# MLP activation of a Mamba-plus-SDF kernel: VectorE takes both PSUM banks of the second half in depths 2 and 6, in place of one bank in depths 2, 4 and 6

## The chip, the cores and the metric

The program runs on one NeuronCore of a Trainium2 chip. The metric is the device time of one execution in microseconds (us). All data is fp32.

## The reference

The kernel computes two layers. The first is a group norm followed by a Mamba block (a scan over 16384 tokens, 16 states) with a residual. The second, which the change touches, is a group norm, a small network of 1x1 convolutions that gives 16 features per pixel, and then a four-layer MLP that is evaluated at 128 depths per pixel:

```python
feat = jnp.broadcast_to(f[:, :, None, :, :], (B, 16, D, D, D))
feat = jnp.concatenate([feat, pts], axis=1).reshape(B, 17, -1)
h = _lrelu(_conv1x1(feat, mw1, mb1))   # 17 -> 32
h = _lrelu(_conv1x1(h, mw2, mb2))      # 32 -> 32, the second activation
h = _lrelu(_conv1x1(h, mw3, mb3))      # 32 -> 16
sdf = jax.nn.sigmoid(_conv1x1(h, mw4, mb4))
```

`_lrelu(x)` is `x` where `x >= 0` and `0.01 x` elsewhere. With B = 4 and D = 128 the MLP sees 4 x 128 x 128 x 128 points.

## The kernel before

The order of the work is written out by hand: each engine has its own program, and semaphores tie them together. The first two thirds of the time are layer 0 (the Mamba block). The rest is layer 1, 128 tiles (`layer1(n)`, n from 0 to 127), each with a loop over 8 depths (k from 0 to 7). A depth of a tile is 32 channels x 16 groups of 512 points, held as 128 partitions x 4 x 512.

For one depth the MLP goes over the engines as follows.

- VectorE, `leaky1` (L1288): the first activation, one instruction over 128x2048 into the buffer `t1`, two depths ahead of the matmuls.
- TensorE, `mm2` (L715): the second layer's matmuls into `m2_ps`, four PSUM banks, of which there is one copy only. Half 0 fills banks 0 and 1, half 1 banks 2 and 3; in the profile the two halves are one group of 32 rows.
- ScalarE, `leaky2` (L999): the second activation from PSUM into `t2`, one Prelu with bias for half 0 and one for half 1, each 128x1024.
- TensorE, `mm3` (L728, 16 rows), one depth behind `mm2`, into `m3_ps`; ScalarE, `leaky3` (L1005), the third activation; TensorE, `mm4` (L738, 8 rows) once for two depths, placed after `mm2` and `mm3` of depths 1, 3, 5 and 7; ScalarE, `sdf` (L1010), once per tile in front of depth 4; VectorE, `sdf` (L1305), which adds the residual.

On TensorE the order within a depth k is `mm2` of k, half 0 and half 1, then `mm3` of k - 1, then `mm4` where there is one. As `m2_ps` has one copy, half 0 of the next depth waits until half 0 of this one has been read, and half 1 likewise. On ScalarE the order is `leaky2` half 0, `leaky2` half 1, `leaky3` of k - 1. On VectorE it is `leaky1` of k + 2, then VectorE's part of depth k.

That part exists in the depths in `SHARED`, which are 2, 4 and 6. There ScalarE's half 1 covers bank 2 alone (128x512), and VectorE makes bank 3 in two instructions: a bias addition from PSUM into `t2` (`TENSOR_SCALAR`, L1296, signals `s_hb`) and in place `max(0.01 v, v)` (`SCALAR_TENSOR_TENSOR`, L1298, signals `s_hv`). The next depth's `mm2` half 1 waits for `s_hb` too, and `mm3` of this depth for `s_hv`.

Beside this, in three of four tiles up to tile 111, the features of later tiles are made: `first_layer` and `second_layer` (matmuls L667 and L675; ScalarE L954 and L959) stand in depth 0, `third_layer` (L680) in depth 4, and in the fourth tile `spread_g` (VectorE, L1279 and L1280, two of 128x512) in front of `leaky1` of depth 5.

Of the kernel before, what the change touches and what calls it, by code (L numbers as in the profile page):

```python
# [6 lines left out]
ALU = mybir.AluOpType  # L7
ACT = mybir.ActivationFunctionType
# [13 lines left out]
GQ = 4  # L22
NG = 8
DEPTHS = P // NG
SHARED = (2, 4, 6)
SLOPE = 0.01
EPS = 1e-5

# [7 lines left out]
def mamba_sdf_kernel(nc, x, w_in_t, conv_w_t, conv_b, ln_w, ln_b, w_cd_t, w_dt_t, a_log,  # L36
# [8 lines left out]
    with ExitStack() as ctx:  # L45
        def sb(name, shape, dt=F32):
            return ctx.enter_context(nc.sbuf_tensor(name, shape, dt))

        def sem(name):
            return ctx.enter_context(nc.semaphore(name))  # L50
# [42 lines left out]
        b2t = sb("b2t", [P, P])  # L93
# [33 lines left out]
        def over(k, n):  # L127
            return arena[:, k * L:(k + n) * L]

        def halves(k):  # L130
# [23 lines left out]
        t2 = [over(16 + 4 * i, 4).rearrange("p (k l) -> p k l", k=GQ) for i in range(4)]  # L154
# [11 lines left out]
        m2_ps, m3_ps = ps[:, 0:4, :], ps[:, 4:6, :]  # L166
# [29 lines left out]
        s_f2, s_f2l = sem("s_f2"), sem("s_f2_leaky")  # L196
        s_gp, s_g = sem("s_g_product"), sem("s_g")
        s_l1, s_m2 = sem("s_h1"), sem("s_mm2")
        s_t2, s_m3 = sem("s_h2"), sem("s_mm3")
        s_hb, s_hv = sem("s_h2_biased_by_vector"), sem("s_h2_by_vector")  # L200
        s_t3, s_m4 = sem("s_h3"), sem("s_mm4")
        s_sg, s_ob, s_out = sem("s_sdf"), sem("s_out_ready"), [sem("s_out_stored0"), sem("s_out_stored1")]
# [2 lines left out]
                     s_f1: 2, s_f2: 1, s_gp: 1, s_m2: 2 * NG, s_m3: NG, s_m4: NG // 2}  # L205
        act_counts = {s_sq: 1, s_lv: 1, s_rs: 1, s_c3: 1, s_sz: 2, s_u: 2, s_rows: 1, s_btc: 1,
                      s_del: 1, s_dut: 1, s_dga: 1, s_dA: 2 * UNITS, s_car: UNITS // 2, s_f1l: 2, s_f2l: 1,
                      s_t2: 2 * NG, s_t3: NG, s_sg: 1}
        pool_counts = {s_du: 1, s_dg: 2, s_ch: UNITS}
        dve_counts = {s_xn: 1, s_scan: 2 * UNITS, s_sk: 2, s_yg: 2, s_res: 1, s_st1: 1,  # L210
                      s_g: 1, s_l1: NG, s_hb: len(SHARED), s_hv: len(SHARED), s_ob: 1}

# [39 lines left out]
        def point(n, k):  # L252

            return NG * (n % DEPTHS) + k

        def images(phase):

            return slice(0, B - 1) if phase == 0 else slice(B - 1, B)
# [149 lines left out]
        def _(pe):  # L408
# [297 lines left out]
            def mm2(t, k):  # L706
                pe.wait_ge(s_l1, t * NG + (k + 1))
                for half in range(2):

                    pe.wait_ge(s_t2, t * (2 * NG) + (2 * k + half - 1))  # L710
                    if half == 1 and k - 1 in SHARED:
                        pe.wait_ge(s_hb, t * len(SHARED) + SHARED.index(k - 1) + 1)
                    for j in (2 * half, 2 * half + 1):
                        for q in range(GQ):
                            m = mm(m2_ps[32 * q:32 * q + 32, j, :], w2s[32 * j:32 * j + 32, :],  # L715
                                   t1[k % 4][32 * j:32 * j + 32, q, :], start=True, stop=True)
                    m.then_inc(s_m2, 1)

            def mm3(t, k):
                pe.wait_ge(s_t2, t * (2 * NG) + (2 * k + 2))  # L720
                if k in SHARED:
                    pe.wait_ge(s_hv, t * len(SHARED) + SHARED.index(k) + 1)
                pe.wait_ge(s_t3, t * NG + k)
                if t == 1 and k == 0:
                    pe.wait_ge(s_yg, 2 * NT + 2)
                for r in range(2):
                    for j in range(4):
                        m = mm(m3_ps[32 * j:32 * j + 32, r, :], m3[64 * r:64 * r + 64, :],  # L728
                               t2[k % 4][64 * r:64 * r + 64, j, :], start=True, stop=True)
                m.then_inc(s_m3, 1)  # L730
# [50 lines left out]
            for n in range(NT):  # L781
                layer1(n)
            mm3(NT, NG - 1)
            for v in (2, 3):
                mm4(NT, v)
# [3 lines left out]
        def _(act):  # L789
            A = nc.scalar.activation  # L790
# [14 lines left out]
            def group_rstd1(phase, at):  # L805
                n = images(phase)
                act.wait_ge(s_gv1, phase + 1)
                A(lnv1[:, n], at, ACT.Ln, bias=epsc[:, :]).then_inc(s_lnv1, 1)
                act.wait_ge(s_lnv1, phase + 1)
                A(gr1[:, n], lnv1[:, n], ACT.Exp, scale=-0.5).then_inc(s_gr1, 1)  # L810
# [139 lines left out]
            def first_layer(f, pair):  # L950
                b = (f - 1) // (T // 4)
                act.wait_ge(s_f1, 2 * f + pair + 1)
                act.wait_ge(s_f2, f)
                A(f1[pair], first_ps(f, pair), ACT.Prelu, bias=b1r[:, b:b + 1], alpha=SLOPE).then_inc(s_f1l, 1)  # L954

            def second_layer(f):
                act.wait_ge(s_f2, f + 1)
                act.wait_ge(s_gp, f)
                A(f2, first_ps(f, 0), ACT.Prelu, bias=bs2[:, :], alpha=SLOPE).then_inc(s_f2l, 1)  # L959
# [32 lines left out]
            def leaky2(t, n, k, half):  # L992
                act.wait_ge(s_m2, t * (2 * NG) + (2 * k + half + 1))
                if half == 0:
                    act.wait_ge(s_m3, t * NG + (k - 3))
                    if t == 1 and k == 2:
                        act.wait_ge(s_ch, UNITS * (NT + 1))
                last, bias = 3 if half == 1 and k in SHARED else 2 * half + 2, point(n, k)
                A(t2[k % 4][:, 2 * half:last, :], m2_ps[:, 2 * half:last, :], ACT.Prelu, bias=b2t[:, bias:bias + 1], alpha=SLOPE).then_inc(s_t2, 1)  # L999

            def leaky3(t, k):
                act.wait_ge(s_m3, t * NG + (k + 1))

                act.wait_ge(s_m4, (t - 1) * (NG // 2) + 2 * (k // 4) + 2)
                A(t3[k], m3_ps, ACT.Prelu, bias=bm3[:, :], alpha=SLOPE).then_inc(s_t3, 1)  # L1005

            def sdf(t):
                act.wait_ge(s_m4, t * (NG // 2) + NG // 2)
                act.wait_ge(s_ob, t)
                A(sg, m4_ps, ACT.Sigmoid, bias=bm4[:, :]).then_inc(s_sg, 1)  # L1010

            def layer1(n):
                t, first, ahead = n + 1, n == 0, n // 4 + GQ < NT // 4
                f, part = n // 4 + GQ + 1, n % 4
                for k in range(NG):
                    if k == 4 and not first:
                        sdf(t - 1)
                    if n == 1 and k == 4:
                        group_rstd1(1, f_ps[:, 0:1])
                    leaky2(t, n, k, 0)  # L1020
                    leaky2(t, n, k, 1)
                    if k >= 1:
                        leaky3(t, k - 1)
                    elif not first:
                        leaky3(t - 1, NG - 1)
                    if ahead:
                        if k == (4 if first else 0) and part < 2:
                            first_layer(f, part)
                        if k == 0 and part == 2:
                            second_layer(f)  # L1030
# [8 lines left out]
            for n in range(NT):  # L1039
                layer1(n)  # L1040
# [65 lines left out]
        def _(dve):  # L1106
            V = nc.vector
# [174 lines left out]
            def leaky1(n, k):  # L1282
                t, s = n + 1, n // DEPTHS
                dve.wait_ge(s_m2, t * (2 * NG) + 2 * (k - 3))
                if n % DEPTHS == 0 and k == 0:
                    dve.wait_ge(s_g, GQ * (s + 1) + 1)
                i = point(n, k)
                V.scalar_tensor_tensor(out=t1[k % 4].rearrange("p q l -> p (q l)"), in0=g[s % 2], scalar=neg_p[:, i:i + 1], in1=gs_[s % 2],  # L1288
                                       op0=ALU.max, op1=ALU.add).then_inc(s_l1, 1)

            def leaky2(t, k):
                n, i = t * len(SHARED) + SHARED.index(k) + 1, point(t - 1, k)
                dve.wait_ge(s_m2, t * (2 * NG) + 2 * k + 2)
                dve.wait_ge(s_m3, t * NG + (k - 3))
                v = t2[k % 4][:, 3, :]
                V.tensor_scalar(v, m2_ps[:, 3, :], b2t[:, i:i + 1], None, ALU.add).then_inc(s_hb, 1)  # L1296
                dve.wait_ge(s_hb, n)
                V.scalar_tensor_tensor(out=v, in0=v, scalar=SLOPE, in1=v, op0=ALU.mult, op1=ALU.max).then_inc(s_hv, 1)  # L1298

# [133 lines left out]
```

## Time and profile before

| | |
|---|---|
| median of 3 runs | 9186.32 us (9183.76 to 9192.8) |
| the profiled execution, its span | 9187.9 us |
| mean granted TensorE clock | 0.990 |
| busy over the span: PE, DVE, ACT, POOL | 8745.0, 8546.7, 8034.0, 5790.0 us |
| first and last `sdf` on ScalarE (L1010), 128 of them | 6001.1 and 9183.9 us from the start |

The profiled execution is 1.6 us longer than the median. Between the first and the last `sdf` lie 127 tiles, 25.06 us each on average; that is the stretch in which the change works. PE is TensorE's matmuls, DVE is VectorE, ACT is ScalarE. A busy PE is not a PE at its peak: matmuls on different rows of the array run beside each other, and a group that waits in its middle shows as a longer group.

### The profile page before, as it was taken

How to read it: one execution, taken by the hardware profiler on the slowest of the kernel's cores; microseconds unless marked ns; L12 is line 12 of the kernel's file. 1: busy time of each engine (PE TensorE's matmuls, PEld its weight loads, DVE VectorE, ACT ScalarE, POOL GpSimd, SP SyncE). 2: the span in 40 equal slices, each digit the busy share in tenths (PEclk: the TensorE clock that was granted, in tenths of full speed). 3: DMA queues.
4: the chain of work that ended last, by engine and by line, in shares of the span. 5: the costliest groups of instructions: out<-in, count | busy, mean ns of one | idle time of the engine just before them, and what ended most of it. 6: DMA issues, size and time to landing. Idle time of an engine off the chain costs nothing. (4 is left out here: it accounts for less than half of the span.)

```text
span 9187.9 us, 446057 instructions
## 1 busy us (share of the span) xinstructions
PE 8745.0 (95%) x199698; PEld 3699.9 (40%) x199698; DVE 8546.7 (93%) x7166; ACT 8034.0 (87%) x12789; POOL 5790.0 (63%) x2582
## 2 busy tenths in 40 slices
PE   7999999999999999999999999899999999999999
PEld 4555555555555555555555555422222222222221
DVE  7999999999999999999999999889999999999998
ACT  6888888888887888888888888799999999999999
POOL 6999999999999999999999999800000000000000
PEclk9999999999999999999999999999999999999999
DMA  3333333333333333333333333211101101111100
GB/s 118 98 97 89 84 84 88 96 96 93 85 86 82 96 96 97 87 86 81 84 86 85 86 87 84 83 34 34 34 32 33 38 32 32 34 34 32 34 23 19
DMA packets 394196, 638.79 MB, mean 70 GB/s; under 512 B 97872, under 2 KB 98610, under 8 KB 391778
## 3 DMA queue, kind: packets, MB, share of 16 engines
q1 hardware_dynamic: 389184, 608.56, 23.7%
q8 instruction: 1577, 25.84, 1.2%
q14 instruction: 329, 2.70, 0.1%
q10 hardware_dynamic: 2498, 1.00, 0.0%
q0 software_dynamic: 608, 0.70, 0.0%
HBM read 270.13 MB, written 71.30 MB: 37 GB/s over the span
## 5 line engine op out<-in xcount | busy, mean ns | idle before, releaser
L1216 DVE TENSOR_TENSOR_SCAN arena<-arena,carried,ps 128x512 f32<-128x512 f32 x3968 | 4758.8, 1259 | 278.8 <-PE ps L533 259.8
L1057 POOL TENSOR_TENSOR arena<-arena 128x1024 f32<-128x1024 f32 x2048 | 4818.4, 2430 | 100.1 <-PE ps L544 42.4
L891 ACT ACTIVATE arena<-arena,a_neg 128x512 f32<-128x512 f32 x4096 | 2662.5, 710 | 10.9 <-DVE arena L1216 4.1
L533 PE MATMUL ps<-arena 64*32 64x128 f32 x131072 | 2307.7, 275 | 62.0 <-DVE arena L1216 40.7
L1288 DVE SCALAR_TENSOR_TENSOR arena<-arena,neg_p 128x2048 f32<-128x2048 f32 x1024 | 2360.1, 2345 | 0.7 <-ACT arena L964 0.7
L533 PEld LDWEIGHTS ps<-arena 64*32 64x32 f32 x131072 | 1850.5, 106 | 1189.5 <-DVE arena L1216 674.8
L999 ACT ACTIVATE arena<-ps,b2t 128x1024 f32<-128x1024 f32 (+1 forms) x2048 | 2042.3, 1067 | 139.1 <-PE ps L715 136.1
L715 PE MATMUL ps<-arena,w2s 32*32 32x512 f32 x32768 | 1443.0, 601 | 103.0 <-ACT arena L999 86.3
L1005 ACT ACTIVATE arena<-ps,bm 128x1024 f32<-128x1024 f32 x1024 | 1184.5, 1157 | 2.4 <-PE ps L728 2.4
L728 PE MATMUL ps<-arena,m 64*32 64x512 f32 x16384 | 1135.6, 601 | 4.2 <-ACT arena L1005 0.9
L544 PE MATMUL ps<-arena,sel 128*32 128x512 f32 x8192 | 1013.0, 613 | 61.1 <-POOL arena L1057 55.8
L476 PE MATMUL ps<-xnf,w_conv 128*128 128x512 f32 x2048 | 984.7, 613 | 5.6 <-issue 3.2
L715 PEld LDWEIGHTS ps<-arena,w2s 32*32 32x32 f32 x32768 | 335.6, 103 | 1155.6 <-issue 550.9
L1074 POOL TENSOR_TENSOR arena<-dmask,b_t 128x1024 f32<-128x1024 f32 x384 | 754.8, 1966 | 57.8 <-ACT b_t L860 57.8
L881 ACT ACTIVATE arena<-dmask,b_t 128x64 f32<-128x64 f32 x2048 | 503.9, 341 | 103.8 <-PE ps L533 100.7
L728 PEld LDWEIGHTS ps<-arena,m 64*32 64x32 f32 x16384 | 220.5, 104 | 885.8 <-issue 885.7
L738 PE MATMUL ps<-arena,m 128*32 128x512 f32 x4096 | 546.1, 605 | 1.3 <-ACT arena L1005 1.3
L476 PEld LDWEIGHTS ps<-xnf,w_conv 128*128 128x128 f32 x2048 | 357.9, 189 | 393.2 <-issue 389.1
L1296 DVE TENSOR_SCALAR arena<-ps,b2t 128x512 f32<-128x512 f32 x384 | 286.7, 747 | 242.5 <-PE ps L715 240.1
L873 ACT ACTIVATE arena<-ps 128x1024 f32<-128x1024 f32 x128 | 131.3, 1026 | 435.5 <-PE ps L517 435.5
L544 PEld LDWEIGHTS ps<-arena,sel 128*32 128x32 f32 x8192 | 221.6, 111 | 501.2 <-issue 401.3
L895 ACT ACTIVATE carried<-arena 128x4 f32<-128x4 f32 x1023 | 202.0, 197 | 225.6 <-DVE arena L1216 222.4
(141 smaller groups left out, 5849.8 us busy)
## 6 DMA issues: line engine op xcount, KB each, us to landing
arena<-arena SPq DMA_DIRECT2D x4096, 64.0 KB, 2.4
arena<-c_d SPq DMA_DIRECT2D x1024, 128.0 KB, 3.1
xr<-in_x SPq DMA_DIRECT2D x128, 256.0 KB, 3.3
x_d<-xr SPq DMA_DIRECT2D x128, 256.0 KB, 3.3
xs<-x_d SPq DMA_DIRECT2D x128, 256.0 KB, 4.1
xr<-x_d SPq DMA_DIRECT2D x128, 256.0 KB, 3.6
out<-arena SPq DMA_DIRECT2D x128, 256.0 KB, 2.4
xs<-in_x SPq DMA_DIRECT2D x96, 256.0 KB, 3.3
```

The source lines that it names most:

```text
L476: m = mm(pp[:, h, :], w_conv[:, k, h, :], xn[:, k:k + L], start=k == 0, stop=not first and k == TAPS - 1)
L533: k = mm(dst, du_t[i % 2][64 * r:64 * r + 64, c, 32 * e:32 * e + 32], diag[gp][64 * r:64 * r + 64, c, j, :], start=True, stop=True)
L544: m = mm(y_ps[32 * q:32 * q + 32, :], sel[:, :], hc[(4 * k + q) % CR][:, gi, :], start=k % 2 == 0 and gi == 0, stop=k % 2 == 1 and gi == 1)
L715: m = mm(m2_ps[32 * q:32 * q + 32, j, :], w2s[32 * j:32 * j + 32, :], t1[k % 4][32 * j:32 * j + 32, q, :], start=True, stop=True)
L728: m = mm(m3_ps[32 * j:32 * j + 32, r, :], m3[64 * r:64 * r + 64, :], t2[k % 4][64 * r:64 * r + 64, j, :], start=True, stop=True)
L891: A(dA[(UNITS * t + m) % DR][:, gi, :], drep[:, e, :], ACT.Exp, scale=a_neg[:, e, 2 * gp + gi:2 * gp + gi + 1]).then_inc(s_dA, 1)
L999: A(t2[k % 4][:, 2 * half:last, :], m2_ps[:, 2 * half:last, :], ACT.Prelu, bias=b2t[:, bias:bias + 1], alpha=SLOPE).then_inc(s_t2, 1)
L1005: A(t3[k], m3_ps, ACT.Prelu, bias=bm3[:, :], alpha=SLOPE).then_inc(s_t3, 1)
L1057: nc.gpsimd.tensor_tensor(hc[m % CR], H[:, m % HR, :, :], crep[:, 2 * gp:2 * gp + 2, :], ALU.mult).then_inc(s_ch, 1)
L1074: d = nc.gpsimd.tensor_tensor(dst, one, col, ALU.mult)
L1216: V.tensor_tensor_scan(H[:, m % HR, gi, :], dA[(UNITS * t + m) % DR][:, gi, :], dbu[m % 2].rearrange("p (l g) -> p g l", g=2)[:, gi, :], 0 ...
L1288: V.scalar_tensor_tensor(out=t1[k % 4].rearrange("p q l -> p (q l)"), in0=g[s % 2], scalar=neg_p[:, i:i + 1], in1=gs_[s % 2], op0=ALU.max, ...
```

## The change

`SHARED` becomes (2, 6). In these depths ScalarE makes half 0 alone and VectorE both banks of half 1, 128x1024 in each of its two instructions. In the other six depths, 4 now among them, ScalarE makes both halves, 128x1024 each. ScalarE's signal is split into one semaphore per half, so that what waits for half 1 waits either for ScalarE or for VectorE, by the depth.

```diff
-SHARED = (2, 4, 6)
+SHARED = (2, 6)
+OWN = tuple(k for k in range(NG) if k not in SHARED)
...
             def mm2(t, k):
...
-                    pe.wait_ge(s_t2, t * (2 * NG) + (2 * k + half - 1))
-                    if half == 1 and k - 1 in SHARED:
+                    if half == 0:
+                        pe.wait_ge(s_ta, t * NG + k)
+                    elif k - 1 in SHARED:
                         pe.wait_ge(s_hb, t * len(SHARED) + SHARED.index(k - 1) + 1)
+                    else:
+                        pe.wait_ge(s_tb, t * len(OWN) + own_until(k - 1))
...
             def mm3(t, k):
-                pe.wait_ge(s_t2, t * (2 * NG) + (2 * k + 2))
+                pe.wait_ge(s_ta, t * NG + k + 1)
                 if k in SHARED:
                     pe.wait_ge(s_hv, t * len(SHARED) + SHARED.index(k) + 1)
+                else:
+                    pe.wait_ge(s_tb, t * len(OWN) + own_until(k))
...
             def leaky2(t, n, k, half):
...
-                last, bias = 3 if half == 1 and k in SHARED else 2 * half + 2, point(n, k)
-                A(t2[k % 4][:, 2 * half:last, :], m2_ps[:, 2 * half:last, :], ACT.Prelu, bias=b2t[:, bias:bias + 1], alpha=SLOPE).then_inc(s_t2, 1)
+                bias, done = point(n, k), s_tb if half else s_ta
+                A(t2[k % 4][:, 2 * half:2 * half + 2, :], m2_ps[:, 2 * half:2 * half + 2, :], ACT.Prelu, bias=b2t[:, bias:bias + 1], alpha=SLOPE).then_inc(done, 1)
...
                     leaky2(t, n, k, 0)
-                    leaky2(t, n, k, 1)
+                    if k not in SHARED:
+                        leaky2(t, n, k, 1)
...
-                v = t2[k % 4][:, 3, :]
-                V.tensor_scalar(v, m2_ps[:, 3, :], b2t[:, i:i + 1], None, ALU.add).then_inc(s_hb, 1)
+                v = t2[k % 4][:, 2:4, :]
+                V.tensor_scalar(v, m2_ps[:, 2:4, :], b2t[:, i:i + 1], None, ALU.add).then_inc(s_hb, 1)
```

The rows below are the programs' own order, in a tile of the steady part. L1009, L1015 and L1020 of the new file are L999, L1005 and L1010 of the old; L1299, L1307, L1309 and L1316 are L1288, L1296, L1298 and L1305; L723, L738 and L748 are L715, L728 and L738; L685 is L680.

First ScalarE, from `leaky2` of depth 2 to `leaky3` behind depth 5 (a row with x2 is both halves of a depth). Before:

```order
L999 ACTIVATE arena<-ps,b2t 128x1024
L999 ACTIVATE arena<-ps,b2t 128x512
L1005 ACTIVATE arena<-ps,bm 128x1024
L999 ACTIVATE arena<-ps,b2t 128x1024 x2
L1005 ACTIVATE arena<-ps,bm 128x1024
L1010 ACTIVATE arena<-ps,bm 128x512
L999 ACTIVATE arena<-ps,b2t 128x1024
L999 ACTIVATE arena<-ps,b2t 128x512
L1005 ACTIVATE arena<-ps,bm 128x1024
L999 ACTIVATE arena<-ps,b2t 128x1024 x2
L1005 ACTIVATE arena<-ps,bm 128x1024
```

The same stretch of the changed kernel:

```order
L1009 ACTIVATE arena<-ps,b2t 128x1024
L1015 ACTIVATE arena<-ps,bm 128x1024
L1009 ACTIVATE arena<-ps,b2t 128x1024 x2
L1015 ACTIVATE arena<-ps,bm 128x1024
L1020 ACTIVATE arena<-ps,bm 128x512
L1009 ACTIVATE arena<-ps,b2t 128x1024 x2
L1015 ACTIVATE arena<-ps,bm 128x1024
L1009 ACTIVATE arena<-ps,b2t 128x1024 x2
L1015 ACTIVATE arena<-ps,bm 128x1024
```

The 512-wide instruction of depth 2 is gone, and that of depth 4 is 1024 wide.

Then TensorE from half 1 of depth 5's `mm2` on, in a tile whose `third_layer` stands in depth 4 (half 0 of that `mm2` is in front, `mm3` is that of depth 4), with what each first matmul waits for. Before:

```order
L715 MATMUL ps<-arena,w2s 32x512 [waits s_h2_biased_by_vector,s_h2]
L715 MATMUL ps<-arena,w2s 32x512 x7
L728 MATMUL ps<-arena,m 32x512 [waits s_h3,s_h2_by_vector,s_h2]
L728 MATMUL ps<-arena,m 32x512 x7
L738 MATMUL ps<-arena,m 32x512 [waits s_sdf,s_h3]
```

and the changed kernel:

```order
L723 MATMUL ps<-arena,w2s 32x512 [waits s_h2_half1]
L723 MATMUL ps<-arena,w2s 32x512 x7
L738 MATMUL ps<-arena,m 32x512 [waits s_h3,s_h2_half1,s_h2_half0]
L738 MATMUL ps<-arena,m 32x512 x7
L748 MATMUL ps<-arena,m 32x512 [waits s_sdf,s_h3]
```

Behind depth 4 TensorE no longer waits for VectorE, and waits for ScalarE's second half instead.

Last VectorE, in a tile without `spread_g`, from `leaky1` of depth 4 (the last of the first row) on. Before:

```order
L1288 SCALAR_TENSOR_TENSOR arena<-arena,neg_p 128x2048 x4
L1296 TENSOR_SCALAR arena<-ps,b2t 128x512
L1298 SCALAR_TENSOR_TENSOR arena<-arena 128x512
L1288 SCALAR_TENSOR_TENSOR arena<-arena,neg_p 128x2048 x2
L1296 TENSOR_SCALAR arena<-ps,b2t 128x512
L1298 SCALAR_TENSOR_TENSOR arena<-arena 128x512
L1288 SCALAR_TENSOR_TENSOR arena<-arena,neg_p 128x2048
L1305 TENSOR_TENSOR arena<-arena,xr 128x512
```

and the changed kernel:

```order
L1299 SCALAR_TENSOR_TENSOR arena<-arena,neg_p 128x2048 x4
L1307 TENSOR_SCALAR arena<-ps,b2t 128x1024
L1309 SCALAR_TENSOR_TENSOR arena<-arena 128x1024
L1299 SCALAR_TENSOR_TENSOR arena<-arena,neg_p 128x2048 x3
L1316 TENSOR_TENSOR arena<-arena,xr 128x512
```

The pair of depth 4 is gone, and that of depth 2 is twice as wide; that of depth 6, which follows, too.

## Rows read from the trace of the kernel before

**Rows 1.** Busy time by stretch: us; busy us (instructions) by engine; clock, DMA.

```profile
core 0: us, PE busy (x) PEld busy (x) DVE busy (x) ACT busy (x) POOL busy (x), PEclk, DMA share, GB/s
...
6200.00:9100.00 2900.00, 2817.08 (x48481) 598.17 (x48476) 2676.54 (x1788) 2789.63 (x2969) 0.00 (x0) 1.00 0.10 32
```

**Rows 2.** Groups by line, 6200 to 9100 us: busy, mean ns | idle before, releasers.

```profile
L1288 DVE SCALAR_TENSOR_TENSOR arena<-arena,neg_p 128x2048 f32<-128x2048 f32 x925 | 2130.6, 2344 | 0.0
L999 ACT ACTIVATE arena<-ps,b2t 128x1024 f32<-128x1024 f32 x1504 | 1646.1, 1147 | 110.4 <-PE ps L715 107.7
L715 PE MATMUL ps<-arena,w2s 32*32 32x512 f32 x29605 | 1301.2, 599 | 80.2 <-ACT arena L999 72.5 <-DVE arena L1296 6.1
...
L1296 DVE TENSOR_SCALAR arena<-ps,b2t 128x512 f32<-128x512 f32 x348 | 259.8, 746 | 211.6 <-PE ps L715 209.4
...
L1298 DVE SCALAR_TENSOR_TENSOR arena<-arena 128x512 f32<-128x512 f32 x347 | 240.0, 692 | 11.9
```

**Rows 3.** Timeline, PE, a tile without features: start, us, engine, line.

```profile
9085.91 1.16 PE L715 MATMUL ps<-arena,w2s 32*32 32x512 f32 x32
...
9088.36 1.58 PE L715 MATMUL ps<-arena,w2s 32*32 32x512 f32 x32 [0.24 <-ACT arena L999]
9089.95 1.09 PE L728 MATMUL ps<-arena,m 64*32 64x512 f32 x16
...
9091.97 1.16 PE L715 MATMUL ps<-arena,w2s 32*32 32x512 f32 x32
...
9094.55 1.58 PE L715 MATMUL ps<-arena,w2s 32*32 32x512 f32 x32 [0.36 <-ACT arena L999]
...
9106.66 2.00 PE L715 MATMUL ps<-arena,w2s 32*32 32x512 f32 x32 [0.24 <-ACT arena L999]
```

**Rows 4.** Timeline, ACT, the same tile: depths 6 and 0, each with the row behind.

```profile
9099.34 1.69 ACT L999 ACTIVATE arena<-ps,b2t 128x1024 f32<-128x1024 f32 x2 [0.34 <-PE ps L715]
9100.93 1.12 ACT L1005 ACTIVATE arena<-ps,bm 128x1024 f32<-128x1024 f32 x1
...
9105.40 2.12 ACT L999 ACTIVATE arena<-ps,b2t 128x1024 f32<-128x1024 f32 x2 [0.34 <-PE ps L715]
9107.41 1.12 ACT L1005 ACTIVATE arena<-ps,bm 128x1024 f32<-128x1024 f32 x1
```

**Rows 5.** Timeline, DVE, the same tile: its part of depth 2.

```profile
9087.27 0.75 DVE L1296 TENSOR_SCALAR arena<-ps,b2t 128x512 f32<-128x512 f32 x1 [1.68 <-PE ps L715]
9088.05 0.69 DVE L1298 SCALAR_TENSOR_TENSOR arena<-arena 128x512 f32<-128x512 f32 x1
9088.66 4.61 DVE L1288 SCALAR_TENSOR_TENSOR arena<-arena,neg_p 128x2048 f32<-128x2048 f32 x2
```

**Rows 6.** Groups by line, VectorE, 0 to 120 us (setup), both 1024 wide.

```profile
L1116 DVE TENSOR_TENSOR w_conv<-arena 128x1024 f32<-128x1024 f32 x1 | 1.2, 1220 | 5.6 <-issue 5.6
...
L1138 DVE TENSOR_SCALAR w_conv<-w_conv,lnw 128x1024 f32<-128x1024 f32 x1 | 0.7, 743 | 0.0
```

**Rows 7.** Timeline, PE, a tile with `spread_g` (depths 6, 7), the next (2, 3).

```profile
7569.99 1.16 PE L715 MATMUL ps<-arena,w2s 32*32 32x512 f32 x32
...
7573.77 1.09 PE L715 MATMUL ps<-arena,w2s 32*32 32x512 f32 x16 [0.23 <-DVE arena L1296]
7574.79 1.09 PE L728 MATMUL ps<-arena,m 64*32 64x512 f32 x16
...
7583.29 1.57 PE L715 MATMUL ps<-arena,w2s 32*32 32x512 f32 x32
...
7585.89 1.56 PE L715 MATMUL ps<-arena,w2s 32*32 32x512 f32 x32
7587.45 1.09 PE L728 MATMUL ps<-arena,m 64*32 64x512 f32 x16
```

**Rows 8.** Timeline, DVE, the same two tiles: its parts of depths 6 and 2.

```profile
7572.88 0.74 DVE L1296 TENSOR_SCALAR arena<-ps,b2t 128x512 f32<-128x512 f32 x1
...
7584.97 0.75 DVE L1296 TENSOR_SCALAR arena<-ps,b2t 128x512 f32<-128x512 f32 x1 [1.57 <-PE ps L715]
```

More of the change, by code:

```diff
@@ L198, in mamba_sdf_kernel @@
         s_l1, s_m2 = sem("s_h1"), sem("s_mm2")
-        s_t2, s_m3 = sem("s_h2"), sem("s_mm3")
+        s_ta, s_tb, s_m3 = sem("s_h2_half0"), sem("s_h2_half1"), sem("s_mm3")
         s_hb, s_hv = sem("s_h2_biased_by_vector"), sem("s_h2_by_vector")
@@ L207, in mamba_sdf_kernel @@
                       s_del: 1, s_dut: 1, s_dga: 1, s_dA: 2 * UNITS, s_car: UNITS // 2, s_f1l: 2, s_f2l: 1,
-                      s_t2: 2 * NG, s_t3: NG, s_sg: 1}
+                      s_ta: NG, s_tb: len(OWN), s_t3: NG, s_sg: 1}
         pool_counts = {s_du: 1, s_dg: 2, s_ch: UNITS}
@@ L254, in point, with own_until @@
             return NG * (n % DEPTHS) + k
+        def own_until(k):
+            return sum(j <= k for j in OWN)
         def images(phase):
```

## The prediction

> **What bounds the kernel now.** I read the busy times by stretch first [rows 1]. In 2900 us of the MLP TensorE is busy 2817 us (97%), ScalarE 2790 (96%), VectorE 2677 (92%), and the granted clock is 1.00. Three engines near full mean that no share of busy time names the bound, so the groups come next, and in them the idle time with its releaser [rows 2]. ScalarE's `leaky2` sits idle for TensorE's `mm2`; `mm2` sits idle for ScalarE's `leaky2`; VectorE sits idle 211.6 us in front of its bias addition, for `mm2`, and hardly for anything else. So TensorE and ScalarE hand four PSUM banks to and fro, and VectorE has time to spare. What the loop is worth stands in the timeline.
>
> In TensorE's timeline of a tile without features [rows 3] the reader sees `mm2` groups of depths 2, 3, 4, 5 and 1. From depth 2 to depth 3 it is 2.45 us (9085.91 to 9088.36); this is the way through ScalarE's half 0 and back. From depth 3 to depth 4 it is 3.61 us, and here TensorE runs without a stop: `mm2`, `mm3`, `mm4`. In such a stretch only the length of the `mm2` group can vary, and it has three values. It is 1.16 us where both halves come together (depths 2, 4). It is 1.58 us in depths 3 and 5, where half 1 waits until ScalarE has read the second half of a depth in `SHARED`, which is 512 wide. It is 2.00 us in depth 1, whose predecessor, depth 0, is not in `SHARED`, so that the second half is 1024 wide. ScalarE's own timeline has the same difference [rows 4]: 1024 and 512 take 1.59 us (9099.34 to 9100.93), twice 1024 takes 2.01 (9105.40 to 9107.41).
>
> **The change, part by part.** A measurement of this kernel tells about 0.2% (18 us) from no change.
>
> Depth 4 goes back to ScalarE with a full second half. Depth 5's `mm2` group then goes from 1.58 to 2.00 us, as in depth 1, and `mm3` and `mm4` follow without a gap: +0.42 us a tile, 128 tiles, **+54 us**. No cover is left for it, as TensorE is the engine that runs through there.
>
> Depths 2 and 6 lose ScalarE's second half, and VectorE's two instructions become twice as wide. Neither exists 1024 wide before, so I work them out. Going from 512 to 1024 columns costs 0.53 us between the 692 ns of L1298 [rows 2] and the 1220 ns of L1116 [rows 6], both from SBUF with two inputs at full width. Between L1298 and the 2344 ns of L1288 it is 0.55 for each 512. I take 0.53: bias addition 1.28, `max` 1.22 us. VectorE starts 1.36 us after depth 2's `mm2` (9085.91 to 9087.27), the `max` starts 0.03 after the addition's end, as now [rows 3, 5], and TensorE starts 0.15 us after a VectorE instruction that it waited for (7572.88 + 0.74 to 7573.77) [rows 7, 8]. So `mm3` of depth 2 may start 1.36 + 1.28 + 0.03 + 1.22 + 0.15 = 4.04 us after depth 2's `mm2`. It starts at 9089.95 now, which is 4.04 as well. Half 1 of depth 3's `mm2` gets its bank at 1.36 + 1.28 + 0.15 = 2.79, a little earlier than through ScalarE, but what that gives is taken by `mm3` waiting for the `max`: **0 us**. What is late next is that `max`.
>
> The bounds for the pair are far apart. Below: both instructions at the 743 ns of L1138 [rows 6], a 1024-wide addition from SBUF; then the VectorE way is over before the `mm2` group of depth 3 is, the group goes from 1.58 to 1.16, and each of two depths saves 0.42 us a tile, 108 us. Above: each costs twice its 512-wide form, 0.21 + 0.17 us more than I took, 97 us. The value taken lies by L1116 and by the step to L1288; for the addition by its own 746 ns at 512 from PSUM, already the time of 1024 in L1138.
>
> Tiles with features: ScalarE has an instruction more in depth 0 and comes later. In such a tile VectorE's part of depth 2 starts 1.68 us after `mm2` (7583.29 to 7584.97), so that `mm3` may start at 1.68 + 2.53 + 0.15 = 4.36, against 4.16 now (7583.29 to 7587.45) [rows 7, 8]. That is +0.20 us in three of four of the first 112 tiles, 84 tiles: **+17 us**. In the fourth, with `spread_g`, VectorE comes late to depth 6, 2.89 us after `mm2` (7569.99 to 7572.88), and `mm3` starts at 4.80. Of two pairs of 1.39 us [rows 5] between, one of 1.28 + 0.03 + 1.14 = 2.45 is left (its last 0.08 us lies under the next instruction), 0.33 less, and TensorE is 0.42 later by depth 5; the part starts at 2.14 and `mm3` at 2.14 + 2.53 + 0.15 = 4.82: nothing.
>
> VectorE's own time rises by 2 x 2.45 - 3 x 1.39 = 0.73 us a tile and is hidden by the 1.68 us for which it stands in front of depth 2 [rows 5]; without that cover it would be 93 us. ScalarE's time falls by three times 1.59 less 2.01 and twice half of 2.01, 0.75 us a tile [rows 4]; it lies in waits for `mm2` and counts nothing. Layer 0 and the split of one semaphore into two move no work: 0.
>
> Two instructions fewer on ScalarE also mean a fixed part less: 1.59 less half of 2.01 is 0.58 for 512 columns, so twice 0.58 against 1.00, 0.16 us an instruction [rows 4]. The Trainium skill, "VectorE: DVE Perf Modes", section on the TRN2 errata, says that "a single large tile pays it once; many small tiles pay it per-tile", a rule for fewer and wider instructions on VectorE and ScalarE. By it the sum would be about 2 x 0.16 x 128 = 41 us less time; the trace agrees on the fixed part, and shows it on an engine that waits.
>
> The sum is 54 + 0 + 17 = **71 us** more. The profiled execution spans 9187.9 us, 1.6 above the median of 9186.3; the changed kernel's median becomes 9186.3 + 71, or 9257 us.
>
> **The rivals.** *ScalarE's occupied time is the bound* (faster). Then the 0.75 us a tile counts whole, 96 us: 9090 us. For it: ScalarE is 96% busy, and most of `mm2`'s idle time ends with it [rows 1, 2]. Against it: ScalarE's own waits end with `mm2` [rows 2, 4], and the stretch from depth 3 to 4 is all TensorE's [rows 3]. It decides if the interval of 2.45 us, too, gets shorter with ScalarE's work. The Trainium skill, "ScalarE: Activation LUTs", rules for kernel authors, would have additions and maxima on VectorE and not on ScalarE; by that rule, this rival is what happens. Chance 0.08.
>
> *VectorE's pair ends earlier than I took* (from less slow to faster). At the lower bound it is 54 - 108 = -54: 9132 us. From 0.21 us less for the pair on, depth 4's loss is made good and the time stands still. Against it is the 746 ns of the addition from PSUM [rows 2] beside the 743 ns for twice the columns from SBUF [rows 6]: what makes L1138 fast is not seen on PSUM. The same page on VectorE, section on why PSUM operands drop a tier, holds fp32 from PSUM to one element a cycle; the trace agrees with these two numbers. Chance 0.14, of which 0.08 ends within 0.2% and 0.06 faster.
>
> *VectorE's pair is longer, or VectorE comes late to depths 2 and 6* (slower still). At the upper bound it is 9257 + 97 = 9354 us. For it: 92% busy and 0.73 us a tile more. Against it: 1.68 us of idle time in front of depth 2. Chance 0.08.
>
> **How the numbers follow.** The forecast has 0.70. A tenth of a microsecond on the pair is 26 us either way, 9231 to 9283; the range goes on into both neighbours, down to about no change and up to half of the upper bound's extra: 9190 to 9300 us. Left out are the first rival, most of the second's faster part and half of the third. Faster is 0.08 + 0.06 = 0.14, the same 0.08, slower 0.70 + 0.08 = 0.78.
>
> **What would show it.** In the profile after: `mm2` groups of depth 5 of 2.00 us, in a row with depth 1; the bias addition at 1.28 and the `max` at 1.22 us, 256 of each; `mm3` behind depths 2 and 6 starting 4.04 us after `mm2` of the depth, with VectorE's L1309 as what it waits for; tiles without features 0.42 us longer; ScalarE less busy and longer idle for `mm2`. I am wrong if `mm3` there starts much before 4.0 us (second rival), if tiles get shorter although depth 5's group is 2.00 us long (first), or if VectorE has no idle time left in front of depth 2 (third).

## The result, and the profile after

The changed kernel takes 9233.1 us (median of four runs, 9223.9 to 9238.2); the kernel before, run beside it, 9189.6 us. The ratio is 1.0047, 95% interval 1.0033 to 1.0062: slower by 43 us, 30 to 57. The forecast was 71 us slower, 9257 us, with a range from 9190 to 9300.

Four views of the changed kernel answer to those of before. L1299, L1009, L723, L738, L748, L1307 and L1309 are `leaky1`, ScalarE's `leaky2`, `mm2`, `mm3`, `mm4` and VectorE's two instructions; L1015 and L1020 are `leaky3` and `sdf`. First the busy times of the same 2900 us as in [rows 1] (TensorE, weight loads, VectorE, ScalarE, GpSimd; clock and DMA behind):

```profile
6200.00:9100.00 2900.00, 2784.02 (x47852) 589.91 (x47840) 2736.65 (x1537) 2720.10 (x2703) 0.00 (x0) 1.00 0.10 32
```

VectorE is up by 60 us to 94%, ScalarE down by 70 us to 94%, TensorE down from 97 to 96%. These shares do not tell a slower kernel; TensorE's count does. In the same 2900 us it makes 47852 matmuls, where it made 48481, 1.3% fewer. The groups by line of the same stretch, as in [rows 2]:

```profile
L1009 ACT ACTIVATE arena<-ps,b2t 128x1024 f32<-128x1024 f32 x1599 | 1716.0, 1121 | 148.9 <-PE ps L723 144.1
L723 PE MATMUL ps<-arena,w2s 32*32 32x512 f32 x29216 | 1282.2, 599 | 65.2 <-ACT arena L1009 34.7 <-DVE arena L1299 30.5
...
L738 PE MATMUL ps<-arena,m 64*32 64x512 f32 x14624 | 1011.9, 600 | 50.8 <-DVE arena L1309 43.6 <-ACT arena L1009 5.6
...
L1307 DVE TENSOR_SCALAR arena<-ps,b2t 128x1024 f32<-128x1024 f32 x229 | 293.9, 1284 | 155.7 <-PE ps L723 155.7
L1309 DVE SCALAR_TENSOR_TENSOR arena<-arena 128x1024 f32<-128x1024 f32 x229 | 280.6, 1225 | 7.9
```

The bias addition takes 1284 ns and the `max` 1225; I had worked out 1.28 and 1.22 us. There is a new wait: `mm3` for the `max`, 43.6 us of 50.8. ScalarE's wait for `mm2` has grown by 36 us. TensorE's timeline of a tile without features, as in [rows 3]; the first row is depth 5, then come depths 2, 3, `mm3` of depth 2, and depth 4:

```profile
9015.61 2.00 PE L723 MATMUL ps<-arena,w2s 32*32 32x512 f32 x32 [0.26 <-DVE arena L1299]
...
9032.14 1.16 PE L723 MATMUL ps<-arena,w2s 32*32 32x512 f32 x32
...
9034.59 1.33 PE L723 MATMUL ps<-arena,w2s 32*32 32x512 f32 x32 [0.24 <-ACT arena L1009]
9036.14 1.09 PE L738 MATMUL ps<-arena,m 64*32 64x512 f32 x16 [0.21 <-DVE arena L1309]
...
9038.16 1.16 PE L723 MATMUL ps<-arena,w2s 32*32 32x512 f32 x32
```

Depth 5's group is 2.00 us long, where it was 1.58. Depth 3's is 1.33, where it was 1.58, but `mm3` does not follow at once: it waits for L1309 and starts 4.00 us after depth 2's `mm2` (9032.14 to 9036.14). VectorE and ScalarE in the same stretch:

```profile
9013.19 4.61 DVE L1299 SCALAR_TENSOR_TENSOR arena<-arena,neg_p 128x2048 f32<-128x2048 f32 x2
...
9033.50 1.28 DVE L1307 TENSOR_SCALAR arena<-ps,b2t 128x1024 f32<-128x1024 f32 x1 [0.91 <-PE ps L723]
9034.82 1.23 DVE L1309 SCALAR_TENSOR_TENSOR arena<-arena 128x1024 f32<-128x1024 f32 x1
```

```profile
9014.33 2.14 ACT L1009 ACTIVATE arena<-ps,b2t 128x1024 f32<-128x1024 f32 x2
...
9035.78 2.12 ACT L1009 ACTIVATE arena<-ps,b2t 128x1024 f32<-128x1024 f32 x2 [0.24 <-PE ps L723]
9037.79 1.12 ACT L1015 ACTIVATE arena<-ps,bm 128x1024 f32<-128x1024 f32 x1
9038.79 0.70 ACT L1020 ACTIVATE arena<-ps,bm 128x512 f32<-128x512 f32 x1
```

VectorE still has 0.91 us to spare in front of depth 2 (it was 1.68). Two things are to be read with care here. From depth 3's `leaky2` at 9035.78 on, ScalarE runs without a gap through `leaky3` and `sdf` to depth 4's `leaky2`; more on that below. And the 9015.61 row puts depth 5's wait down to VectorE's `leaky1`. By the program, `mm2` of depth 5 waits for `leaky1` of depth 5 and for ScalarE's half 0 of depth 4. The two `leaky1` from 9013.19 on are those of depths 6 and 7, so depth 5's was over when they began; the first of them ends at 9015.5, and the view takes that end, the nearest. ScalarE's half 0 starts at 9014.33, and `mm2` 1.28 us later. In the tile of before, where the profile names ScalarE in front of depth 5 [rows 3], it is much the same, 1.30 us (9093.25 to 9094.55). Its row on ScalarE, with `sdf` in front:

```profile
9093.25 1.74 ACT L999 ACTIVATE arena<-ps,b2t 128x1024 f32<-128x1024 f32 x2
```

So this is ScalarE's wait, and the 30.5 us of `mm2` that the groups give to L1299 are not shown to be VectorE's.

To say where the time went I take, from TensorE's timeline, the way from the first matmul of one depth's `mm2` to that of the next, the median over tiles 40 to 99 (without features: tiles 116 to 125), in us. Only the four ways that differ are shown; the fifth number is the whole tile.

| tiles | kernel | 3 to 4 | 4 to 5 | 5 to 6 | 7 to 0 | tile |
|---|---|---|---|---|---|---|
| without features (16) | before | 3.60 | 2.58 | 3.60 | 3.60 | 24.78 |
| | after | 3.57 | 2.47 | 4.03 | 3.56 | 25.03 |
| `first_layer` in depth 0 (56) | before | 3.58 | 2.58 | 3.60 | 3.60 | 24.90 |
| | after | 3.74 | 2.45 | 4.03 | 3.57 | 25.33 |
| `second_layer`, `third_layer` (28) | before | 3.58 | 3.20 | 3.16 | 3.60 | 25.09 |
| | after | 3.74 | 3.20 | 3.28 | 3.57 | 25.33 |
| `spread_g` (28) | before | 3.60 | 2.58 | 3.60 | 4.36 | 25.54 |
| | after | 3.57 | 2.47 | 4.03 | 4.35 | 25.80 |

By these, 16 x 0.25 + 56 x 0.43 + 28 x 0.24 + 28 x 0.26 = 42 us, near the 43 us of the medians. In the profiled runs the time from the first to the last `sdf` on ScalarE grew from 3182.8 to 3223.2 us, by 40.

### The profile page after: what moved, and what is told of

It reads as the page before. It is cut to its first block and busy times, and to the rows that moved or that the text cites. A ratio compares the mean times of both kernels' runs of the same rounds, so it can differ in the third digit from the quotient of the medians.

```text
span 9235.0 us, 445035 instructions
## 1 busy us (share of the span) xinstructions
PE 8744.6 (95%) x199698; PEld 3696.5 (40%) x199698; DVE 8649.6 (94%) x6910; ACT 8003.4 (87%) x12533; POOL 5791.8 (63%) x2582
## 5 line engine op out<-in xcount | busy, mean ns | idle before, releaser
L1299 DVE SCALAR_TENSOR_TENSOR arena<-arena,neg_p 128x2048 f32<-128x2048 f32 x1024 | 2352.8, 2347 | 0.7 <-ACT arena L974 0.7
L1009 ACT ACTIVATE arena<-ps,b2t 128x1024 f32<-128x1024 f32 x1792 | 1923.0, 1121 | 184.2 <-PE ps L723 179.1
L723 PE MATMUL ps<-arena,w2s 32*32 32x512 f32 x32768 | 1441.5, 601 | 88.1 <-ACT arena L1009 44.5
L738 PE MATMUL ps<-arena,m 64*32 64x512 f32 x16384 | 1135.7, 600 | 57.5 <-DVE arena L1309 48.3
L1015 ACT ACTIVATE arena<-ps,bm 128x1024 f32<-128x1024 f32 x1024 | 1150.9, 1124 | 36.6 <-PE ps L738 35.0
L723 PEld LDWEIGHTS ps<-arena,w2s 32*32 32x32 f32 x32768 | 332.8, 103 | 1141.5 <-issue 638.8
L738 PEld LDWEIGHTS ps<-arena,m 64*32 64x32 f32 x16384 | 222.3, 104 | 941.0 <-issue 910.3
L748 PE MATMUL ps<-arena,m 128*32 128x512 f32 x4096 | 545.4, 605 | 1.3 <-ACT arena L1015 1.3
L1307 DVE TENSOR_SCALAR arena<-ps,b2t 128x1024 f32<-128x1024 f32 x256 | 328.6, 1284 | 184.0 <-PE ps L723 184.0
```

What stands on the lines that cost most here:

```text
L748: m = mm(m4_ps[32 * quadrant:32 * quadrant + 32, :], m4[:, v, :], t3[4 * (v // 2) + quadrant][:, v % 2, :], start=v == 0, stop=v == NG // ...
L1009: A(t2[k % 4][:, 2 * half:2 * half + 2, :], m2_ps[:, 2 * half:2 * half + 2, :], ACT.Prelu, bias=b2t[:, bias:bias + 1], alpha=SLOPE).then_i ...
```

## The experiments

The theory from here on, A: the time of a tile is set by how long `mm2` of an odd depth, and `mm3` behind it, wait for the second half of the even depth in front. Depth 4's full second half on ScalarE lengthens depth 5; the wider pairs cost nothing by themselves. Rivals: B, the wider pairs are the cost; C, VectorE's load is; D, ScalarE's is. The kernel before was run again beside these, in three groups with medians of 9193.2, 9194.7 and 9189.1 us; each ratio is to the runs of its own group.

**One bank in two depths.** Depth 4 is given up, and nothing is widened (edit of the kernel before):

```diff
-SHARED = (2, 4, 6)
+SHARED = (2, 6)
```

> The kernel before with SHARED = (2, 6), one bank each: depth 4 is given up and nothing is widened. Theory A (depth 4's full second half lengthens the matmul group of depth 5, the wider pairs cost nothing): the way from depth 5 to depth 6 goes from 3.60 to 4.03 us in tiles without third_layer, depth 4 to 5 stays 2.58, and in tiles with spread_g VectorE is less late to depth 6 (from 4.36 to about 3.6); time about 9210 us (9198 to 9225). Rival B (the loss of the changed kernel comes from the wider pairs): the time stays near 9190. Rival C (VectorE's load is what counts): VectorE has 1.39 us a tile less, so faster than 9180. Rival D (ScalarE's occupied time counts): ScalarE has 0.42 us a tile more, about 9243.

Measured: 9224.1 us against 9193.2, ratio 1.0034 (1.0021 to 1.0047), at the upper end of A's figures. Depth 5 to 6 takes 4.03 us in tiles without features and of `first_layer`, depth 4 to 5 stays 2.58, and in the tile with `spread_g` depth 7 to 0 falls from 4.36 to 3.60. Depth 5's group in a tile without features, and VectorE's bias additions from 6200 to 9100 us:

```profile
9016.66 2.00 PE L715 MATMUL ps<-arena,w2s 32*32 32x512 f32 x32 [0.37 <-ACT arena L999]
```

```profile
L1296 DVE TENSOR_SCALAR arena<-ps,b2t 128x512 f32<-128x512 f32 x230 | 172.7, 751 | 388.3 <-PE ps L715 388.3
```

C is out: VectorE's bias addition waits 388.3 us for `mm2`, where it was 211.6 [rows 2], and the kernel is slower. B would have left the time alone. D's 9243 us lies above the interval (9212 to 9236), and D does not fit the changed kernel either, where ScalarE has less to do and the time is longer. So giving up depth 4 is worth the greater part of the loss by itself. By the ways it costs some 50 us (0.43 in 100 tiles, 0.25 in the 28 with `third_layer`), and 21 of them come back where VectorE is no longer late (0.76 in 28).

**One bank in four depths.** The other way round: depth 0 is added (edit of the kernel before).

```diff
-SHARED = (2, 4, 6)
+SHARED = (0, 2, 4, 6)
```

> The kernel before with SHARED = (0, 2, 4, 6), one bank each: depth 0 is added. Theory A: the way from depth 1 to depth 2 goes from 4.03 to 3.60 us in tiles without features, VectorE's idle time in front of depth 2 falls from 1.68 us to about 0.3 and no wait for VectorE appears; time about 9160 us (9145 to 9175), faster than before. Rival C (VectorE's load is what counts, 1.39 us a tile more): 9190 or slower.

Measured: 9159.4 us, ratio 0.9961 (0.9948 to 0.9975): faster than the kernel before, and where A put it. Depth 1's group on TensorE, with `mm3` behind it, and VectorE's additions of depths 0 and 2:

```profile
8958.91 1.58 PE L715 MATMUL ps<-arena,w2s 32*32 32x512 f32 x32 [0.24 <-ACT arena L999]
8960.50 1.09 PE L728 MATMUL ps<-arena,m 64*32 64x512 f32 x16
```

```profile
8958.01 0.74 DVE L1296 TENSOR_SCALAR arena<-ps,b2t 128x512 f32<-128x512 f32 x1
...
8963.92 0.74 DVE L1296 TENSOR_SCALAR arena<-ps,b2t 128x512 f32<-128x512 f32 x1
```

The group of depth 1 is 1.58 us, where it was 2.00 [rows 3]. Neither addition has idle time in front of it, where about 0.3 us had been expected in front of depth 2. Over the 2900 us from 6200 on little is left in front of all of them, 10.9 us of the 211.6 in [rows 2]:

```profile
L1296 DVE TENSOR_SCALAR arena<-ps,b2t 128x512 f32<-128x512 f32 x469 | 349.8, 746 | 10.9 <-PE ps L715 5.1
```

VectorE is the busiest engine now, 2873 of the 2900 us (99%), and the kernel is still faster. That is C's end.

**Depth 4 back.** The changed kernel, with one bank of depth 4 on VectorE beside two banks of depths 2 and 6:

```diff
-SHARED = (2, 6)
-OWN = tuple(k for k in range(NG) if k not in SHARED)
+WIDE = (2, 6)
+SHARED = (2, 4, 6)
+OWN = tuple(k for k in range(NG) if k not in WIDE)
...
+                last = 3 if half and k in SHARED else 2 * half + 2
...
+                low = 2 if k in WIDE else 3
+                v = t2[k % 4][:, low:4, :]
+                V.tensor_scalar(v, m2_ps[:, low:4, :], b2t[:, i:i + 1], None, ALU.add).then_inc(s_hb, 1)
```

In the lines left out, half 1 of depth 5's `mm2` and `mm3` of depth 4 wait for both engines, and ScalarE leaves half 1 out in `WIDE` alone.

> The changed kernel with depth 4 given back to VectorE for one bank: depths 2 and 6 two banks, depth 4 one. Theory A with VectorE's own limit: its time per tile would be 8 x 2.26 + 2 x 2.45 + 1.39 + 0.60 = 24.97 us against 24.78 of a tile, so it comes late to depths 4 and 6 and the gain of 0.42 us at depth 5 is more than lost: 9300 to 9380 us. Rival E (giving up depth 4 was the whole loss, VectorE still has cover): 9233 - 50, about 9180 us.

Measured: 9457.5 us, ratio 1.0287 (1.0273 to 1.0301). E is out, and the loss is above A's range. `mm2` of depth 6 and of depth 7 (two rows, half by half), `mm3` of depth 6 and `mm4` in a tile without features, the busy times around them, and VectorE's addition of depth 2 in the same tile:

```profile
9249.31 1.16 PE L724 MATMUL ps<-arena,w2s 32*32 32x512 f32 x32
...
9251.76 1.09 PE L724 MATMUL ps<-arena,w2s 32*32 32x512 f32 x16 [0.24 <-ACT arena L1011]
9253.32 1.09 PE L724 MATMUL ps<-arena,w2s 32*32 32x512 f32 x16 [0.47 <-DVE arena L1310]
9254.63 1.93 PE L739 MATMUL ps<-arena,m 64*32 64x512 f32 x16 [0.21 <-issue]
9256.49 1.87 PE L749 MATMUL ps<-arena,m 128*32 128x512 f32 x8
```

```profile
9244.00:9254.50 10.50, 9.45 (x168) 1.82 (x152) 10.43 (x9) 9.39 (x10) 0.00 (x0) 1.00 0.17 52
9254.60:9258.30 3.70, 3.67 (x26) 0.44 (x26) 3.70 (x2) 2.15 (x2) 0.00 (x0) 0.54 0.02 4
```

```profile
9238.49 1.28 DVE L1310 TENSOR_SCALAR arena<-ps,b2t 128x1024 f32<-128x1024 f32 x1 [0.91 <-PE ps L724]
```

Half 1 waits for VectorE's addition, which comes late to depth 6, as A has it: `mm3` of depth 6 starts 5.32 us after that depth's `mm2` (9249.31 to 9254.63), where it was 4.00 in the changed kernel. That VectorE's time as a whole is the limit, as A's 24.97 us a tile had it, is not so: such a tile takes 26.00 us at full clock, and VectorE still stands idle for 0.91 us in front of depth 2.

Then comes what nobody had put down: from 9254.6 to 9258.3 the granted clock is 0.54, about the lower of TensorE's two levels (1.2 of 2.4 GHz), and `mm3` takes 1.93 us in place of 1.09. Before it fell, TensorE had stood for 0.24 and 0.47 us within one `mm2` group. But the same waits stand in other tiles without a fall, as in this one, again the second half of depth 7 and `mm3`:

```profile
9175.32 1.09 PE L724 MATMUL ps<-arena,w2s 32*32 32x512 f32 x16 [0.47 <-DVE arena L1310]
9176.63 1.09 PE L739 MATMUL ps<-arena,m 64*32 64x512 f32 x16 [0.21 <-issue]
```

So why it falls in one tile and not in another is not shown. Over the 2900 us from 6200 on the mean granted clock is 0.97, against 1.00 in [rows 1]. Two costs lie on each other here, VectorE's lateness and the clock, and the trace tells them apart. Where the clock stays, the next tile's `mm2` starts 2.02 us after `mm3` of depth 6; in 61 of the 125 tiles read the clock falls there, and it starts after 3.49 to 3.66 us. That is 93 us in all. From the first `mm2` to the last, the profiled run is 226 us longer than that of the changed kernel; the other 133 are VectorE's lateness, with the gain at depth 5 taken off. Without the 93, by this estimate, the kernel would take about 9365 us, inside A's range.

**Where ScalarE's freed time goes.** Two edits of the changed kernel, the wide pair in one depth alone:

```diff
-SHARED = (2, 6)
+SHARED = (2,)
```

> The changed kernel with SHARED = (2,), two banks: ScalarE makes both halves in depth 6 too. Theory A: from depth 7 to depth 0 4.03 us in place of 3.57, from depth 3 to 4 still 3.57, and, as ScalarE is still free of half 1 in depth 2 ahead of sdf, from depth 4 to 5 still 2.47; a tile without features 25.49 us. Rival F (the shorter way from depth 4 to 5 comes from depth 4's own change): also 2.47, told apart by the kernel with depth 6 alone. Time about 9270 us.

```diff
-SHARED = (2, 6)
+SHARED = (6,)
```

> The changed kernel with SHARED = (6,), two banks: ScalarE makes both halves in depth 2. Theory A with ScalarE's freed time in front of sdf: depth 3 to 4 goes from 3.57 to 4.03 us, and depth 4 to 5 back from 2.47 to 2.58, as ScalarE comes to sdf as late as before; depth 7 to 0 stays 3.56; a tile without features 25.6 us. Rival F (the shorter way from depth 4 to 5 belongs to depth 4's own change): 2.47 here too, 25.5 us. Time about 9265 us.

Measured: 9273.9 and 9278.4 us, one run each (9270 and 9265 expected). Depths 4 and 5 on TensorE with the pair in depth 2 alone, and then with the pair in depth 6 alone:

```profile
9071.43 1.16 PE L723 MATMUL ps<-arena,w2s 32*32 32x512 f32 x32
...
9073.90 2.00 PE L723 MATMUL ps<-arena,w2s 32*32 32x512 f32 x32 [0.26 <-DVE arena L1299]
```

```profile
9075.66 1.16 PE L723 MATMUL ps<-arena,w2s 32*32 32x512 f32 x32
...
9078.24 2.01 PE L723 MATMUL ps<-arena,w2s 32*32 32x512 f32 x32 [0.36 <-ACT arena L1009]
```

The way from depth 4 to depth 5 is 2.47 us in the first and 2.58 in the second; tiles without features take 25.48 and 25.59 us, as expected. Depth 4 itself is the same in both, so F is out: the shorter way comes from depth 2, two depths earlier. There ScalarE has no second half to make, reaches depth 3 sooner, and the run through depth 3, `leaky3`, `sdf` and depth 4's half 0 starts sooner.

**Without the max.** The changed kernel without VectorE's `max` in depths 2 and 6: those two banks get their bias and no leaky ReLU.

```diff
...
-                    pe.wait_ge(s_hv, t * len(SHARED) + SHARED.index(k) + 1)
+                    pe.wait_ge(s_hb, t * len(SHARED) + SHARED.index(k) + 1)
...
-                dve.wait_ge(s_hb, n)
-                V.scalar_tensor_tensor(out=v, in0=v, scalar=SLOPE, in1=v, op0=ALU.mult, op1=ALU.max).then_inc(s_hv, 1)
```

> The changed kernel without VectorE's max in depths 2 and 6: these two banks get the bias but no leaky ReLU, and mm3 waits for the bias addition alone. Theory A (the max ends last in front of mm3 in depths 3 and 7): depth 3 to 4 and 7 to 0 go from 3.57 to about 3.35 us, where the matmul group of 1.33 us is followed at once; the wait of mm3 for VectorE is gone; about 9140 to 9175 us. Rival G (mm3's wait is covered by something else that is late, ScalarE's leaky3 or mm4): 3.5 us or more, 9215 to 9235 us.

Measured: 9167.5 us, within A's figures and 66 below the changed kernel's median; by the ratios to the kernel before, 0.9968 and 1.0047, it is some 73. Depths 3, 4 and 5 on TensorE in a tile without features, and ScalarE meanwhile:

```profile
8963.94 1.33 PE L723 MATMUL ps<-arena,w2s 32*32 32x512 f32 x32 [0.24 <-ACT arena L1009]
8965.21 1.09 PE L738 MATMUL ps<-arena,m 64*32 64x512 f32 x16
...
8967.22 1.17 PE L723 MATMUL ps<-arena,w2s 32*32 32x512 f32 x32
...
8969.98 2.00 PE L723 MATMUL ps<-arena,w2s 32*32 32x512 f32 x32 [0.49 <-ACT arena L1009]
```

```profile
8965.13 2.12 ACT L1009 ACTIVATE arena<-ps,b2t 128x1024 f32<-128x1024 f32 x2 [0.24 <-PE ps L723]
8967.14 1.11 ACT L1015 ACTIVATE arena<-ps,bm 128x1024 f32<-128x1024 f32 x1
8968.14 0.70 ACT L1020 ACTIVATE arena<-ps,bm 128x512 f32<-128x512 f32 x1
8968.71 2.13 ACT L1009 ACTIVATE arena<-ps,b2t 128x1024 f32<-128x1024 f32 x2
```

`mm3` now follows the group at once, and both depth 3 to 4 and 7 to 0 take 3.28 us: the `max` did end last there, and G is out. But depth 4 to 5 goes from 2.47 to 2.76. From depth 3 to depth 5 it is 6.04 us without the `max` (8963.94 to 8969.98) and 6.04 with it (3.57 + 2.47). ScalarE is the reason: from 8965.13 it runs without a gap for 3.58 us, as it did with the `max` (9035.78 to 9039.36), up to `leaky2` of depth 4, for whose half 0 depth 5 waits. So in depths 3 to 5 of such a tile the `max` and ScalarE's run end at the same time, and only from 7 to 0 is something gained: 0.28 us in tiles without features, 1.07 with `spread_g`. In tiles with `first_layer` 0.14 us is gained in between as well (6.19 to 6.05 from depth 3 to 5).

**`spread_g` moved**, first in the kernel before, then in the changed kernel:

```diff
-                    if k == 5 and i % 4 == 3 and i // 4 + GQ < NT // 4:
+                    if k == 1 and i % 4 == 3 and i // 4 + GQ < NT // 4:
```

In VectorE's program `spread_g` stands in step 5 of the loop, so in front of `leaky1` of depth 7, and after the edit in step 1, in front of that of depth 3.

> The kernel before with spread_g moved from depth 5 to depth 1 of its tile, into VectorE's idle time in front of depth 2. If spread_g makes VectorE late to depth 6 and that is all it costs: depth 7 to 0 in the tile with spread_g goes from 4.36 to 3.60 us, 28 tiles, 21 us: about 9172 us. If its 1.2 us are hidden anyway: 9190.

> The changed kernel with spread_g moved from depth 5 to depth 1 of its tile. Theory A: what the wider pairs cost against one bank in the same two depths (9233 against 9224 us) is VectorE coming late to depth 6 in the tile with spread_g, 4.35 us from depth 7 to 0; moved, this becomes 3.57, with up to 0.2 us coming back at depth 3 of that tile. 28 tiles by 0.6 to 0.78 us, 17 to 22 us: about 9213 us, below the 9224 of one bank in two depths. Rival B (the wider pairs cost time by themselves): 9224 or more.

Measured: 9169.9 us in the kernel before, ratio 0.9974 (0.9963 to 0.9985), and 9215.6 in the changed one, ratio 1.0030 (1.0018 to 1.0042) to the kernel before. In both, depth 7 to 0 of the tile with `spread_g` falls as forecast, from 4.36 to 3.60 and from 4.35 to 3.56; in the changed kernel 0.19 us come back from depth 3 to 4 (3.76 in place of 3.57). The changed kernel's depths 6 and 7 in that tile, with `mm3` of depth 6:

```profile
7582.39 1.16 PE L723 MATMUL ps<-arena,w2s 32*32 32x512 f32 x32
...
7586.39 1.09 PE L738 MATMUL ps<-arena,m 64*32 64x512 f32 x16 [0.21 <-DVE arena L1309]
```

`mm3` starts at 4.00 us, as in a tile without `spread_g`. So what sets the wide pairs back against one bank in the same two depths is VectorE's lateness in that one tile; without features, and with ScalarE's gain, a tile of the changed kernel is 0.18 us shorter (25.03 against 25.21). Whether the changed kernel with `spread_g` moved is faster as a whole than one bank in two depths, 1.0030 against 1.0034, these intervals don't tell.

**Both together**: the kernel before with one bank in four depths, and `spread_g` in the tile in front.

```diff
-SHARED = (2, 4, 6)
+SHARED = (0, 2, 4, 6)
...
-                    if k == 5 and i % 4 == 3 and i // 4 + GQ < NT // 4:
+                    if k == 7 and i % 4 == 2 and i // 4 + GQ < NT // 4:
```

> The kernel before with SHARED = (0, 2, 4, 6), one bank each, and spread_g moved to depth 7 of the tile before. VectorE has about 0.3 us a tile of idle time left and has to catch up 1.2 us: depth 7 to 0 in the tile with spread_g goes from 4.36 to about 3.7 us, and about half of that comes back where VectorE is late to depth 0 or 2 of it; 9159 - 10, about 9150 us. If nothing comes back: 9138. If all does: 9160.

Measured: 9148.7 us, ratio 0.9948 (0.9935 to 0.9960), the lowest median of these kernels, though the interval overlaps with that of one bank in four depths. Depth 7 to 0 of the tile that had `spread_g` is 3.65 us, 0.71 less, and 0.43 come back from depth 1 to 2 (4.03 in place of 3.60), somewhat more than the half that was expected: VectorE, with 8.0 us of idle time in front of its additions over the 2900 us, has no place in which to catch up for nothing.

## Why the prediction was right, and where its size was off

Right, step by step. But for the tiles with `third_layer`, depth 5's `mm2` group went from 1.58 to 2.00 us, the way from depth 5 to 6 by 0.43 (I had 0.42). The pair's two instructions cost what was interpolated. `mm3` of a wide depth starts 4.00 us after its `mm2` (4.04 forecast) and waits for the `max`, and without the `max` it starts sooner. In the tile with `spread_g` VectorE's part of depth 6 was to start 2.14 us after `mm2` and `mm3` after 4.82:

```profile
7597.23 1.16 PE L723 MATMUL ps<-arena,w2s 32*32 32x512 f32 x32
...
7602.01 1.09 PE L738 MATMUL ps<-arena,m 64*32 64x512 f32 x16 [0.21 <-ACT arena L1009]
```

```profile
7599.36 1.28 DVE L1307 TENSOR_SCALAR arena<-ps,b2t 128x1024 f32<-128x1024 f32 x1
7600.68 1.23 DVE L1309 SCALAR_TENSOR_TENSOR arena<-arena 128x1024 f32<-128x1024 f32 x1
```

They started after 2.13 and 4.78. (Here, too, the name in brackets is not the last one: the `max` ends at 7601.91, 0.10 us ahead of `mm3`.) None of the rivals came about.

The sum was 71 us and the measurement 43. Three terms were mis-sized.

- "It lies in waits for `mm2` and counts nothing", of ScalarE's freed time. It counts where ScalarE runs without a gap, from depth 3 through `sdf` to depth 4's first half. Depth 4 to 5 fell from 2.58 to 2.47 us (2.45 in tiles with `first_layer`), which is 0.11 in 44 tiles and 0.13 in 56, 12 us. In tiles with `first_layer` this eats up most of the +0.20 that I had added for VectorE's later start (0.16 measured, from 3.58 to 3.74).
- "+0.42 us a tile, 128 tiles". In the 28 tiles with `third_layer` in depth 4, that matmul stands where depth 5 would have waited, and 5 to 6 grew by 0.12 only: 8 us less. "No cover is left for it" was wrong for these tiles. The cover alone does not make all of it: with one bank in two depths 5 to 6 of these tiles grew to 3.41, by 0.25. The rest is again ScalarE's freed time in depth 2, as the same way takes 3.41 us with the pair in depth 6 alone and 3.28 with it in depth 2 alone; that is 0.13 in 28 tiles, 4 of the 8 us.
- The step from the `max` to `mm3`, 0.15 us, was taken from a wait for the bias addition; in the row at 9034.82 it is 0.10. With depth 3 to 4 and 7 to 0 each some 0.03 us shorter than before, and 0.16 for 0.20 where features are made, this is about 0.03 x 172 + 0.04 x 84 = 9 us (two such ways a tile, of 256 the 84 with features apart).

Together 29 us: 71 - 29 = 42. The rule that was weighed on the fixed part of an instruction ("VectorE: DVE Perf Modes" in the Trainium skill) gave 41 us less time. The page has that rule for instructions that read SBUF, and ScalarE's two missing ones read PSUM. What ScalarE's 96 us of freed time brought was the 12 and the 4 us above, both from depth 2, by where the instruction stood and not by the number of instructions.

## What to carry to other kernels

Where two engines hand one buffer to and fro, ask for every hand-over which half is read last and what stands behind it; a busy share of 96% on each says nothing about it. Sharing a little of many hand-overs was worth more than sharing much of a few: one bank in four depths took 34 us off this kernel, two banks in two depths put 43 on. And before an engine's freed time is put at nothing, look for the stretches in which it runs without a gap, even where its total shows waits.

## What had not been expected

The granted clock is 1.00 from 6200 to 9100 us in every other kernel here. In the kernel with depth 4 back it fell in 61 of the 125 tiles read (all but the first two and the last), each time behind a depth 7 whose `mm2` had waited for VectorE, and the falls cost 93 us. And between depths 3 and 5 of a tile without features three things end within a few hundredths of each other, TensorE's way, VectorE's `max` and ScalarE's run, so that taking the `max` away whole gained nothing there (6.04 and 6.04 us).

The first `sdf` of the profiled run stands at 6007.9 us, 6.8 later than before, of which at most 0.5 belongs to the tile and a half in front of it. The rest lies in layer 0, which the change does not touch. In the profiles of the nine other kernels, which leave layer 0 as it is too, the first `sdf` stands between 5997.1 and 6016.5 us, so 6.8 us is within what one run differs from another.
